# Another order of the work around the scan in the first stage of an adaLN block

## The chip, the cores and the metric

One core of one Trainium2 chip runs the whole program. The metric is the device time in microseconds of one execution, the median of several. The kernel is written with every instruction and every semaphore wait placed by hand: each engine works through its own list in the order in which the code issues it, and an instruction that waits holds everything behind it on that engine.

## What is computed

The input x is 2 sequences of 4096 rows of 512 floats. The reference, cut to what matters:

```python
h = adaln(x); xn = h / norm(h) * 512**0.5 * gamma
q, kv, a = split(xn @ W_qkva.T, 3)                 # 512 columns each
a = sigmoid(a)
y[t] = a[t] * y[t-1] + kv[t]                       # scan along the sequence
x1 = x + gate_a * (q * y)
x2 = adaln(x1)
h = silu(fp4(x2) @ fp4(w_gate).T) * (fp4(x2) @ fp4(w_up).T)   # 1408 columns
out = x1 + gate_f * (fp4(h) @ fp4(w_down).T)
```

`fp4` rounds each block of 16 numbers to eight levels times the block's largest number over 6.

## The kernel before

**Two stages.** Stage one goes through 16 groups of 512 rows (8 of each sequence) and does the attention part; stage two goes through 64 tiles of 128 rows and does the feed-forward part. In stage one the 15 blocks of feed-forward weights (11 of `w_gate` and `w_up`, 4 of `w_down`) are also rounded to fp4, split into two halves and transposed, one block per group, since stage two needs them.

**One group i on TensorE.** For each of four chunks m of 128 columns there are three products, `product_a`, `product_kv` and `product_q` (L1039), 12 matmuls of 512 columns each. Each product has two PSUM banks, used in turn, so product m waits until the reader of product m-2 is done.

**The scan and mix of a chunk on VectorE** (`mix`, L1333 the scan, L1337 the carry, L1339 the product with q): it needs the sigmoid of a (`decays`, ScalarE, L766), kv and q. `mix_ready` counts the L1339 instructions, `state_ready` the scans, `decay_ready` the sigmoids.

**From the mix back to x.** ScalarE splits the four mixes into 16-bit halves (`split_mix`, L773); SyncE transposes them in one DMA (`turn_mix`, L412); ScalarE joins the halves (`join_mix`, L782, four per group); VectorE adds x (`add_x`, L1348, four per group) into `xr`; SyncE stores `xr` (L481), waits for the store, and loads the next group's x into it (L483). All of that for group i-1 is done during group i, by way of one buffer each.

**The input of a group.** VectorE takes statistics (`stats_mean_var`, L1189, L1194); GpSimd makes of them scale and shift (`shifts`); ScalarE applies them (`apply`, L743); GpSimd applies the modulation in `adaln` (L586, L588, four of each per group); ScalarE squares and sums (`squares`, L753); GpSimd takes the root (L591 to L597); ScalarE and VectorE make the halves (`u_hi`, L760, and `u_lo`, L1200), and SyncE transposes them (`turn_u`, L403).

**A block of weights w** passes `w_normalise` (VectorE, L1360 to L1368), `w_steps` (ScalarE, L791), `w_round` (VectorE, L1376, L1379), `w_dequantise` (GpSimd, L620), `w_hi` (ScalarE, L797), `w_lo` (VectorE, L1385), and four transposing DMAs on SyncE (L449). `load_weights(w + 1)` (L424, L425) follows `w_lo(w)`, as all blocks share `w_raw`. The table `W_AT` gives for each step the group and the place in it (-1 to 3) at which it stands; on GpSimd, whose list has no places, the dequantising of every block whose rounding stands in group i comes at the end of group i, behind `adaln(i + 1)` and ahead of `adaln(i + 2)`.

**In group 1** VectorE also takes the maxima of the weights (L1283), which TensorE turns (L995) and spreads (L1000).

**At the end of stage one** the first tiles of stage two are prepared in group 15 (`ffn_stats` L1391, `ffn_apply` L820, `quantise_x` L1404 to L1427, `x_lo` L1435), and `turn_x` (L491) transposes them; the first product of stage two (L1108) waits for that.

Of the kernel before, what the change touches and what calls it, by code (L numbers as in the profile page):

```python
# [59 lines left out]
def adaln_block_kernel(nc, x, w_qkva, gamma, w_gate, w_up, w_down, c, w_mod, out):  # L60
# [23 lines left out]
    with ExitStack() as ctx:  # L84
# [183 lines left out]
        def wait_uT(eng, i):  # L268
# [3 lines left out]
            elif i > 0:  # L272
# [84 lines left out]
        with nc.Block() as block:  # L357
            @block.sync
            def _(sp):
# [358 lines left out]
            def _(act):  # L718
# [137 lines left out]
                def group(i, p, b, first, last):  # L856
# [23 lines left out]
                    weights(-1)  # L880
                    if not more:
                        weights(0)
                        decays(i, 1)
                        split_mix(i, 0)
# [3 lines left out]
                        decays(i, 2)  # L888
                        join_mix(i - 1, (2, 3))
                        split_mix(i, 1)  # L890
                        steps_of_x(0, 0)
                        x_hi(0, 0)
                        ffn_apply(2, 0)
                        decays(i, 3)
                        split_mix(i, 2)
                        steps_of_x(1, 1)
                        x_hi(1, 1)
                        ffn_apply(3, 1)
                        return
                    squares(i + 1, 1 - p)  # L900
                    weights(0)
# [8 lines left out]
                    join_mix(i - 1, (2, 3))  # L910
# [48 lines left out]
            def _(pe):  # L959
# [86 lines left out]
                def product_a(i, p, m):  # L1046
                    if m == 0:
                        wait_uT(pe, i)
                    wait(pe, decay_ready, CH * i + m - 1)
                    product(i, p, m, 2, a_bank, a_ready)  # L1050

                def product_kv(i, p, m):
                    wait(pe, state_ready, CH * i + m - 1)
                    product(i, p, m, 1, kv_bank, kv_ready)

                def product_q(i, p, m):
                    wait(pe, mix_ready, CH * i + m - 1)
                    product(i, p, m, 0, q_bank, q_ready)

                def group(i, p, b, first, last):  # L1060
# [28 lines left out]
                    if i == 1:  # L1089
                        pe.wait_ge(mod_copied, NROW)  # L1090
                        turn_maximum(t_bank[0], col("part_max", 4), wmax_ready, wmax_turned)
                    product_q(i, p, 1)
                    for m in range(2, CH):
                        product_a(i, p, m)
                        if i == 1 and m == 2:
                            spread_maximum(t_bank[0], col("top_diagonal", 4)[0:4, :], wmax_diagonal, wmax_all)
                        product_kv(i, p, m)
                        product_q(i, p, m)
# [70 lines left out]
            def _(dve):  # L1169
# [360 lines left out]
                def group(i, p, b, first, last):  # L1530
# [23 lines left out]
                    if two_more:  # L1554
                        stats_mean_var(i + 2, p)
                    weights(-1)
                    mix(i, p, b, 0, first)
                    if not more:
                        first_stats(0)
                        first_stats(1)  # L1560
# [158 lines left out]
```

## Time and profile before

| what | value |
|---|---|
| median of 3 runs | 1964.21 us (1963.52 to 1964.22) |
| the profiled execution | 1964.21 us |
| its span, first to last instruction | 1962.4 us |
| TensorE busy | 1914.9 us |
| VectorE busy | 1725.8 us |
| GpSimd busy | 1233.3 us |
| granted TensorE clock, mean | 0.991 |

The span is the profiled execution from its first to its last instruction; 1.8 us of the execution lie outside it. Stage one ends, by the last matmul of L1039, at 559.5 us of the span.

### The profile page before, as it was taken

The page shows a single profiled execution, that of the slowest core. Times are in us where ns is not written, and L with a number is a line of the kernel's source. Part 1 is how long each engine was busy: PE and PEld are TensorE (multiplying, and loading weights), DVE is VectorE, ACT ScalarE, POOL GpSimd, SP SyncE. Part 2 cuts the span into 40 slices and gives each one's busy share as a digit, 9 for nine tenths or more (in the row PEclk, how much of TensorE's full clock was granted, in tenths as well). Part 3 has the DMA queues.
Part 4 walks back from the last instruction along what each step waited for, and adds up shares of the span by engine and source line. Part 5 has one row for each costly group of instructions (what it writes and reads, how often), then busy time and mean ns, then how long its engine had stood idle before and what let it go on. Part 6 is the DMA issues. An engine that isn't in the chain of part 4 may idle for free.

```text
span 1962.4 us, 26907 instructions
## 1 busy us (share of the span) xinstructions
PE 1914.9 (98%) x9147; PEld 899.2 (46%) x9147; DVE 1725.8 (88%) x2170; ACT 756.3 (39%) x1013; POOL 1233.3 (63%) x1072
## 2 busy tenths in 40 slices
PE   8999999999969999999999999999999999999998
PEld 3344444444424444444444444444444444444444
DVE  6888787888858999999999999999999999999986
ACT  4565756666533233232323323322332332323221
POOL 1556666666445677677667767766776776776641
PEclk9999999999979999999999999999999999999999
DMA  8968887888762433433343343343334334333323
GB/s 292 295 169 197 189 203 191 220 206 197 182 148 69 99 82 72 94 87 72 85 96 72 76 97 81 73 90 92 73 80 100 73 72 94 86 72 85 90 62 77
DMA packets 487299, 234.98 MB, mean 120 GB/s; under 512 B 425906, under 2 KB 425918, under 8 KB 487236
## 3 DMA queue, kind: packets, MB, share of 16 engines
q1 hardware_dynamic: 487236, 234.17, 49.3%
q8 instruction: 35, 0.57, 0.1%
q14 instruction: 28, 0.23, 0.0%
HBM read 95.43 MB, written 33.57 MB: 66 GB/s over the span
## 4 chain that ended last, share of the span: by engine, by line
PE 70%; DMA 11%; DVE 8%; ACT 3%; issue 3%; SPq 2%; POOL 2%; ACTq 0%; DVEq 0%; POOLq 0%
PE bank L1108 44%; PE bank L1126 15%; PE bank L1130 7%; DMA arena<-arena 6%; DMA x_scratch<-arena 5%; DVE arena L1348 2%; PE bank L1039 2%; ACT arena L782 1%; SPq L449 1%; DVE arena L1333 1%; PE bank L978 1%; ACT arena L797 1%; DVE arena L1339 1%; DVE arena L1200 0%; DMA arena<-in_L_attn_x_dram 0%
## 5 line engine op out<-in xcount | busy, mean ns | idle before, releaser
L1108 PE MATMUL bank<-wgu_hi,arena 128*128 128x512 f16 (+1 forms) x3072 | 871.1, 362 | 19.8 <-DMA arena<-arena 19.4
L1108 PE MATMUL bank<-wgu_lo,arena 128*128 128x512 f16 (+1 forms) x1536 | 556.1, 362 | 0.0
L1039 PE MATMUL bank<-arena,wq_hi 128*128 128x512 f16 x1536 | 458.1, 380 | 7.0 <-DVE arena L1333 7.0
L1108 PEld LDWEIGHTS bank<-wgu_hi,arena 128*128 128x128 f16 x3072 | 301.0, 98 | 330.0 <-issue 23.5
L1039 PE MATMUL bank<-arena,wq_lo 128*128 128x512 f16 x768 | 291.8, 380 | 0.0
L1126 PE MATMUL bank<-wd_hi,arena 128*128 128x512 f16 x693 | 263.7, 380 | 4.4 <-DMA arena<-arena 4.4
L1126 PE MATMUL bank<-wd_lo,arena 128*128 128x512 f16 x693 | 263.7, 380 | 0.0
L1039 PEld LDWEIGHTS bank<-arena,wq_hi 128*128 128x128 f16 x1536 | 149.5, 98 | 191.3 <-DVE arena L1333 12.2
L1108 PEld LDWEIGHTS bank<-wgu_lo,arena 128*128 128x128 f16 x1536 | 150.5, 98 | 154.4 <-issue 1.1
L1442 DVE SCALAR_TENSOR_TENSOR arena<-bank,small,arena 128x512 f32<-128x512 f32 (+1 forms) x192 | 134.0, 699 | 94.2 <-PE bank L1108 94.2
L683 POOL TENSOR_TENSOR arena<-arena 128x512 f32<-128x512 f32 x63 | 153.1, 2430 | 95.4 <-DVE arena L1517 95.4
L827 ACT ACTIVATE arena<-arena 128x512 bf16<-128x512 f32 x64 | 40.3, 629 | 413.8 <-DVE arena L1417 413.8
L641 POOL TENSOR_TENSOR arena<-arena,ln_eps 128x1 f32<-128x1 f32 x64 | 12.5, 195 | 288.8 <-DVE arena L1395 288.8
L848 ACT ACTIVATE arena<-arena 128x1408 f16<-128x1408 f32 (+1 forms) x65 | 88.3, 1359 | 225.2 <-DVE arena L1502 225.2
L652 POOL TENSOR_TENSOR arena<-arena,one_cb 128x512 f32<-128x512 f32 x64 | 163.7, 2557 | 10.2 <-ACT arena L820 10.2
L841 ACT ACTIVATE arena<-bank,small 128x512 f32<-128x512 f32 (+1 forms) x192 | 122.4, 640 | 114.5 <-PE bank L1108 114.5
L1502 DVE TENSOR_TENSOR arena<-arena 128x1408 f32<-128x1408 f32 (+1 forms) x65 | 160.1, 2463 | 2.5 <-POOL arena L673 0.3
L1130 PE MATMUL bank<-wd_hi,arena 128*128 128x512 f16 x693 | 159.9, 379 | 0.0
L654 POOL TENSOR_TENSOR arena<-arena,sbb 128x512 f32<-128x512 f32 x64 | 156.4, 2443 | 5.0
L1495 DVE SCALAR_TENSOR_TENSOR arena<-arena 128x1408 f32<-128x1408 bf16 (+1 forms) x65 | 143.6, 2210 | 0.1
L586 POOL TENSOR_TENSOR arena<-arena,one_ca 128x512 f32<-128x512 f32 x60 | 94.5, 1575 | 56.3 <-ACT arena L743 56.3
L854 ACT ACTIVATE arena<-arena 128x1408 bf16<-128x1408 f32 (+1 forms) x65 | 88.3, 1359 | 84.7 <-DVE arena L1484 84.7
(164 smaller groups left out, 2878.1 us busy)
## 6 DMA issues: line engine op xcount, KB each, us to landing
arena<-in_L_attn_x_dram SPq DMA_DIRECT2D x32, 1024.0 KB, 6.2
arena<-x_scratch SPq DMA_DIRECT2D x128, 256.0 KB, 3.2
x_scratch<-arena SPq DMA_DIRECT2D x16, 1024.0 KB, 8.2
out_dram<-arena SPq DMA_DIRECT2D x64, 256.0 KB, 3.1
arena<-in_L_wmod_dram SPq DMA_DIRECT2D x6, 1024.0 KB, 14.3
arena<-arena SPq DMA_TRANSPOSE x274, 3.5
wgu_hi<-in_L_ffn_w_gate_dram SPq DMA_DIRECT2D x1, 2816.0 KB, 12.0
wgu_lo<-in_L_ffn_w_up_dram SPq DMA_DIRECT2D x1, 2816.0 KB, 19.0
```

The source lines that it names most:

```text
L586: pool.tensor_tensor(u[:, j, :], u[:, j, :], one_ca[:, b, :], ALU.mult).then_inc(ca_ready, 1)
L652: pool.tensor_tensor(xn[p], xn[p], one_cb[:, b, :], ALU.mult).then_inc(f_cb_ready, 1)
L654: pool.tensor_tensor(xn[p], xn[p], sbb[:, b, :], ALU.add).then_inc(f_adaln_ready, 1)
L683: pool.tensor_tensor(gated[p], gated[p], x_res[p], ALU.add).then_inc(x2_ready, 1)
L841: act.activation(h[p][:, at:at + w], g_bank[n][:, 0:w], ACT.Silu, scale=col("gate_scale", B)[:, b:b + 1]).then_inc(silu_gate_ready, 1)
L1039: last = pe.matmul(dst[m % 2][:, :].rearrange("p (j t) -> p j t", j=NJ), w[:, k, at], uT[p][:, half, :, k, :], start=(n == 0), stop=(n == ...
L1108: last = pe.matmul(dst[n][:, 0:w], xT[p][:, half, k, :], wt[:, k, cut], start=(m == 0), stop=(m == 3 * KD - 1))
L1126: pe.matmul(d_bank[p][:, :], hT[p][:, 0, k, :], wt[:, k, :], start=(k == 0 and wt is wd_hi), stop=False)
L1130: last = pe.matmul(d_bank[p][:, :], hT[p][:, 1, k, :], wd_hi[:, k, :], start=False, stop=(k == KF - 1))
L1442: dve.scalar_tensor_tensor(h[p][:, at:at + w], up_bank[n][:, 0:w], col("up_scale", B)[:, b:b + 1], h[p][:, at:at + w], ALU.mult, ALU.mult) ...
L1495: dve.scalar_tensor_tensor(h[p][:, cut], step_h[:, cut], MAGIC, t_h[:, cut], ALU.max, ALU.subtract).then_inc(hq_grid_ready, 1)
L1502: dve.tensor_tensor(blocks(h[p][:, cut]), blocks(h[p][:, cut]), sn_h[p][:, nb].unsqueeze(2).broadcast_to([P, nb.stop - nb.start, BLOCK]), ...
```

## The change

It moves steps of stage one to other places of the same engines' lists, and changes three waits of TensorE into one.

- **Weights.** Blocks 6 to 14 are normalised at the head of group w, rounded after the second mix and finished before its fourth; before, a block was normalised late in group w and finished in group w + 1. Blocks 1 to 5 have places of their own in between, so that the table goes over from the one to the other: block 2's rounding stands in group 3 at place 0, and block 3's also in group 3, at place 3; block 4's is in group 4 at place 2, block 5's in group 5 at place 1.
- **VectorE.** `mix` of chunk 0 comes ahead of the statistics; the first two `add_x` come ahead of `u_lo` and of the mix of chunk 1, the last two ahead of the mix of chunk 2. In group 1 the weights' maxima come behind all four `add_x`.
- **ScalarE.** The joins come earlier to match: two behind `u_hi`, two ahead of the sigmoid of chunk 2.
- **SyncE.** The weights' transposes come behind the store and the load of `xr`, and `load_group` between that store and the wait for it.
- **TensorE.** `product_a` waits for the mix of two chunks earlier; `product_kv` and `product_q` wait for nothing of their own. In group 1 the turning of the maxima comes two products later and their spreading one product later.
- **Group 15** has no weights left and is ordered anew.

```diff
-        W_AT = {0: ((1, 1), (1, 2), (1, 2), (1, 3), (1, 3)), 1: ((2, 0), (2, 1), (2, 1), (2, 2), (2, 2)),
-                2: ((3, -1), (3, 0), (3, 0), (3, 1), (3, 1)), NW - 1: ((NW - 1, 2), (NW - 1, 3), (NW - 1, 3), (NW, 0), (NW, 0))}
+        W_AT = {0: ((1, 1), (1, 1), (1, 2), (1, 3), (1, 3)), 1: ((2, 0), (2, 1), (2, 1), (2, 2), (2, 2)),
+                2: ((2, 3), (3, 0), (3, 0), (3, 1), (3, 1)), 3: ((3, 2), (3, 3), (3, 3), (4, 0), (4, 0)),
+                4: ((4, 1), (4, 2), (4, 2), (4, 3), (4, 3)), 5: ((5, 0), (5, 1), (5, 1), (5, 2), (5, 2))}
-            return W_AT.get(w, ((w, 2), (w + 1, 0), (w + 1, 0), (w + 1, 1), (w + 1, 1)))[step]
+            return W_AT.get(w, ((w, -1), (w, 0), (w, 0), (w, 2), (w, 2)))[step]
...
+                    if i:
+                        turn_mix(i - 1)
+                    if i == NGA - 1:
+                        for t in range(2):
+                            load_normalised(t + 2, t)
+                    if i < NGA - 1:
+                        turn_u(i + 1, 1 - p)
+                    weight_turns(i, -1, 0)
                     if i == 0:
-                        turn_u(1, 1)
                         load_group(3)
                         ffn_rows()
                         load_weights(0)
-                        sp.dma_start(xr, x_group[0]).then_inc(xr_loaded, 16)
-                        return
-                    turn_mix(i - 1)
-                    if i < NGA - 1:
-                        turn_u(i + 1, 1 - p)
-                    weight_turns(i, -1, 1)
-                    if i < NGA - 1:
-                        load_group(i + 3)
                     else:
-                        for t in range(2):
-                            load_normalised(t + 2, t)
-
-                    sp.wait_ge(x1_ready, NJ * i)
-                    sp.dma_start(x1_group[i - 1], xr).then_inc(x1_stored, 16)
-                    sp.wait_ge(x1_stored, 16 * i)
+
+                        sp.wait_ge(x1_ready, NJ * i)
+                        sp.dma_start(x1_group[i - 1], xr).then_inc(x1_stored, 16)
+                        if i < NGA - 1:
+                            load_group(i + 3)
+                        sp.wait_ge(x1_stored, 16 * i)
                     sp.dma_start(xr, x_group[i]).then_inc(xr_loaded, 16)
-                    weight_turns(i, 2, 3)
+                    weight_turns(i, 1, 3)
...
                     squares(i + 1, 1 - p)
-                    weights(0)
                     u_hi(i + 1, 1 - p)
+                    join_mix(i - 1, (0, 1))
                     decays(i, 1)
                     split_mix(i, 0)
-                    join_mix(i - 1, (0, 1))
+                    weights(0)
+                    join_mix(i - 1, (2, 3))
                     weights(1)
                     decays(i, 2)
                     if i + 2 < NGA:
                         apply(i + 2, p)
-                    join_mix(i - 1, (2, 3))
                     split_mix(i, 1)
...
-                    wait(pe, decay_ready, CH * i + m - 1)
+                    wait(pe, mix_ready, CH * i + m - 1)
                     product(i, p, m, 2, a_bank, a_ready)
...
-                    wait(pe, state_ready, CH * i + m - 1)
                     product(i, p, m, 1, kv_bank, kv_ready)
...
-                    wait(pe, mix_ready, CH * i + m - 1)
                     product(i, p, m, 0, q_bank, q_ready)
...
+                    if two_more:
+                        stats_mean_var(i + 2, p)
+                    add_x(i - 1, (0, 1))
+                    u_lo(i + 1, 1 - p)
+                    mix(i, p, b, 1, first)
                     weights(0)
+                    add_x(i - 1, (2, 3))
                     if i == 1:
                         weight_max(2, raw_down[0])
                         weight_max(3, raw_down[1])
-                    u_lo(i + 1, 1 - p)
-                    if i == 1:
                         diagonal(t_bank[0], wmax_turned, wmax_diagonal)
-                    mix(i, p, b, 1, first)
+                    weights(1)
+                    mix(i, p, b, 2, first)
                     if i == 1:
                         weight_scales()
-                    weights(1)
-                    add_x(i - 1, (0, 1))
-                    mix(i, p, b, 2, first)
-                    add_x(i - 1, (2, 3))
                     weights(2)
                     mix(i, p, b, 3, first)
                     weights(3)
```

## Rows read from the trace of the kernel before

**Rows 1.** What TensorE waited for: total us, times, longest.
```profile
PE bank L1108 <- DMA arena<-arena: 19.4, 1, 19.4
PE bank L1039 <- DVE arena L1333: 7.0, 8, 2.0
```
**Rows 2.** GpSimd in order of time, groups 1, 2 and 10: start, duration.
```profile
113.03 1.93 POOL L620 TENSOR_TENSOR arena<-arena 128x1024 f32<-128x1024 f32 x1 [7.37 <-DVE arena L1379]
114.92 1.27 POOL L586 TENSOR_TENSOR arena<-arena,one_ca 128x512 f32<-128x512 f32 x1
...
124.90 1.27 POOL L588 TENSOR_TENSOR arena<-arena,sa 128x512 f32<-128x512 f32 x1
...
381.14 0.19 POOL L591 TENSOR_TENSOR spare<-spare 128x1 f32<-128x1 f32 x1 [3.75 <-ACT arena L753]
```
**Rows 3.** GpSimd's L586 over stage one: nanoseconds least, median, most.
```profile
L586 POOL TENSOR_TENSOR arena<-arena,one_ca x56: 1263/1638/2254, 73.7 to 500.5; 128x512 f32<-128x512 f32 x56
```
**Rows 4.** ScalarE in order of time, groups 1, 2 and 10.
```profile
94.91 1.06 ACT L773 ACTIVATE arena<-arena 128x1024 uint16<-128x1024 uint16 x1 [1.80 <-DMA arena<-arena]
129.32 2.56 ACT L760 ACTIVATE arena<-arena,rnorm 128x512 f16<-128x512 f32 x4 [2.40 <-POOL rnorm L597]
384.90 2.56 ACT L760 ACTIVATE arena<-arena,rnorm 128x512 f16<-128x512 f32 x4 [2.90 <-POOL rnorm L597]
391.07 2.22 ACT L782 ACTIVATE arena<-arena 128x1024 uint16<-128x1024 uint16 x2
```
**Rows 5.** VectorE in order of time, groups 1 to 3, and one pair of group 10.
```profile
92.11 3.08 DVE L1283 TENSOR_REDUCE small<-wd_lo 128x1 f32<-128x2816 f32 x1
108.75 1.28 DVE L1348 TENSOR_TENSOR arena<-arena 128x512 f32<-128x512 f32 x2
121.96 0.75 DVE L1339 SCALAR_TENSOR_TENSOR arena<-bank,ga,arena 128x512 f32<-128x512 f32 x1 [0.51 <-PE bank L1039]
130.08 2.78 DVE L1200 SCALAR_TENSOR_TENSOR arena<-arena,rnorm 128x512 f16<-128x512 f32 x4 [2.83 <-ACT arena L760]
134.15 0.74 DVE L1339 SCALAR_TENSOR_TENSOR arena<-bank,ga,arena 128x512 f32<-128x512 f32 x1
158.57 1.22 DVE L1360 TENSOR_REDUCE arena<-arena 128x64 f32<-128x1024 f32 x1 [4.88 <-DMA arena<-in_L_ffn_w_up_dram]
160.64 1.23 DVE L1368 SCALAR_TENSOR_TENSOR arena<-arena 128x1024 f32<-128x1024 f32 x1
165.07 1.22 DVE L1379 SCALAR_TENSOR_TENSOR arena<-arena 128x1024 f32<-128x1024 bf16 x1
399.74 2.63 DVE L1348 TENSOR_TENSOR arena<-arena 128x512 f32<-128x512 f32 x2
```
**Rows 6.** SyncE's DMA issues in groups 2, 3 and 11: start, time to issue.
```profile
146.68 0.40 SPq L481 DMA_DIRECT2D x_scratch<-arena  x1
158.57 4.84 SPq L412 DMA_TRANSPOSE arena<-arena  x1
411.05 6.99 SPq L412 DMA_TRANSPOSE arena<-arena  x1
```
**Rows 7.** The page, part 6: KB each, median us from issue to landing.
```profile
arena<-in_L_ffn_w_up_dram SPq DMA_DIRECT2D x11, 256.0 KB, 3.2
```
**Rows 8.** The chain that ended last, in groups 10 and 15: start, duration, what.
```profile
371.37 8.67 DMA x_scratch<-arena
...
380.54 9.48 DMA arena<-arena
...
537.80 11.28 DMA arena<-arena
...
567.34 4.36 DMA x_scratch<-arena
```
**Rows 9.** TensorE at its wait in group 1 and at the stage's end: start, duration.
```profile
95.34 0.27 PE L995 MATMUL bank<-ident,small 128*4 128x128 f32 x1 [1.74 <-DVE small L1283]
559.09 0.38 PE L1039 MATMUL bank<-arena,wq_lo 128*128 128x512 f16 x1
578.85 0.58 PE L1108 MATMUL bank<-wgu_hi,arena 128*128 128x512 f16 x1 [19.38 <-DMA arena<-arena]
```

More of the change, by code:

```diff
@@ L879, in group @@
                     decays(i, 0)
-                    weights(-1)
                     if not more:
-                        weights(0)
-                        decays(i, 1)
-                        split_mix(i, 0)
                         join_mix(i - 1, (0, 1))
@@ L887, in group @@
                         ffn_apply(1, 1)
-                        decays(i, 2)
+                        decays(i, 1)
+                        split_mix(i, 0)
+                        weights(0)
                         join_mix(i - 1, (2, 3))
-                        split_mix(i, 1)
                         steps_of_x(0, 0)
                         x_hi(0, 0)
+                        weights(1)
+                        decays(i, 2)
+                        split_mix(i, 1)
+                        weights(2)
                         ffn_apply(2, 0)
+                        steps_of_x(1, 1)
                         decays(i, 3)
                         split_mix(i, 2)
-                        steps_of_x(1, 1)
                         x_hi(1, 1)
                         ffn_apply(3, 1)
+                        weights(3)
                         return
                     squares(i + 1, 1 - p)
-                    weights(0)
                     u_hi(i + 1, 1 - p)
+                    join_mix(i - 1, (0, 1))
                     decays(i, 1)
                     split_mix(i, 0)
-                    join_mix(i - 1, (0, 1))
+                    weights(0)
+                    join_mix(i - 1, (2, 3))
                     weights(1)
@@ L1094, in group @@
                         product_a(i, p, m)
+                        product_kv(i, p, m)
+                        if i == 1 and m == 2:
+                            pe.wait_ge(mod_copied, NROW)
+                            turn_maximum(t_bank[0], col("part_max", 4), wmax_ready, wmax_turned)
+                        product_q(i, p, m)
                         if i == 1 and m == 2:
                             spread_maximum(t_bank[0], col("top_diagonal", 4)[0:4, :], wmax_diagonal, wmax_all)
-                        product_kv(i, p, m)
-                        product_q(i, p, m)
                 groups(group)
@@ L1553, in group @@
                         dve.wait_ge(ffn_rows_kept, 16 * NROW)
-                    if two_more:
-                        stats_mean_var(i + 2, p)
                     weights(-1)
@@ L1558, in group @@
                     if not more:
+                        add_x(i - 1, (0, 1))
                         first_stats(0)
                         first_stats(1)
+                        finish_modulation()
                         weights(0)
-                        finish_modulation()
+                        add_x(i - 1, (2, 3))
                         mix(i, p, b, 1, first)
-                        add_x(i - 1, (0, 1))
                         quantise_x(0, 0)
-                        mix(i, p, b, 2, first)
-                        add_x(i - 1, (2, 3))
                         first_stats(2)
                         x_lo(0, 0)
+                        weights(1)
+                        mix(i, p, b, 2, first)
+                        weights(2)
                         quantise_x(1, 1)
@@ L1573, in group @@
                         first_stats(3)
+                        weights(3)
                         return
+                    if two_more:
+                        stats_mean_var(i + 2, p)
+                    add_x(i - 1, (0, 1))
+                    u_lo(i + 1, 1 - p)
+                    mix(i, p, b, 1, first)
                     weights(0)
+                    add_x(i - 1, (2, 3))
                     if i == 1:
@@ L1578, in group @@
                         weight_max(3, raw_down[1])
-                    u_lo(i + 1, 1 - p)
-                    if i == 1:
                         diagonal(t_bank[0], wmax_turned, wmax_diagonal)
-                    mix(i, p, b, 1, first)
+                    weights(1)
+                    mix(i, p, b, 2, first)
                     if i == 1:
                         weight_scales()
-                    weights(1)
-                    add_x(i - 1, (0, 1))
-                    mix(i, p, b, 2, first)
-                    add_x(i - 1, (2, 3))
                     weights(2)
```

2 lines of the change are left out of this document (removed).

## The prediction

> **What bounds the kernel now.** I read the page first (busy times, as in the table): TensorE is busy for 1914.9 of 1962.4 us, so only what makes it wait, and what ends each of its waits, can matter. The waits of TensorE come next [rows 1]: 19.4 us once, at the hand-over to stage two, and 7.0 us in eight places of stage one, each a kv product that waits for a scan two chunks back. The third view is each engine's instructions in order of time, to see how far behind TensorE the scans are; the fourth the chain that ended last, for what paces the groups.
>
> Twelve products make a group. The third product of group 2 ended when the mix at 121.96 could start [rows 5], and stage one ends at 559.5 [rows 9]; with 2.6 us a product, group 2 begins at 114.1, and the 14 groups from there take (559.5 - 114.1 - 7.0) / 14 = 31.3 us each without their waits, 31.1 without a slow moment of the clock. So group 6 begins at 239.6, group 15 at 528.4, and stage two at 578.85 [rows 9], 50.5 after group 15 began.
>
> The reader is to see two loops behind TensorE. One is `xr`: store, transpose of the mixes, joins, `add_x`, store. In group 10 the chain goes through the store at 371.37 and the transpose at 380.54 [rows 8]; the next group's transpose starts at 411.05 [rows 6], 30.5 us later. It runs just inside 31.1. The other is GpSimd: in group 2, `adaln` could start only as `w_dequantise(0)` ended at 114.96 [rows 2], and `u_hi` came at 129.32 [rows 4]. There the mixes still had some 5 us in hand.
>
> **What the change does, part by part.** The moved instructions cost nothing new; 2170 instructions of VectorE stay. What changes is which loop each is in.
>
> *TensorE's wait.* `product_a(m)` now needs mix m-2: the deadline is one product (2.6) earlier and its condition 0.9 later than the scan's, 3.5 us tighter. At its waits of before, TensorE had none of that in hand. What hides it is an earlier mix; without one it costs 3 to 5 us a wait.
>
> *The long piece common to groups 2 to 5.* `u_lo` and the mix of chunk 1 now stand behind two joins and two `add_x`, which stand behind `u_hi`. From the end of a dequantising to the end of mix 1: `adaln` 114.92 to 126.17 = 11.25 [rows 2]; square and root up to `u_hi` at 129.32 = 3.15 [rows 4]; `u_hi` 2.56; two joins 2.22 [rows 4]; the last `add_x` 0.65 (half of 1.28); `u_lo` and mix 130.08 to 134.89 = 4.8 [rows 5]. Sum 24.6. The upper end: eight of `adaln` at the median 1.64 = 13.1 [rows 3]; root 381.14 to 384.90 = 3.8, with the last square 4.6 [rows 2, 4]; `add_x` 1.3 (half of 2.63) [rows 5]; sum 28.6.
>
> *What stands between that and the next dequantising*, which holds the next `adaln`: normalise 158.57 to 161.87 = 3.3, rounding 2 x 1.22 = 2.45, a pair of `add_x` 1.3 to 2.6 [rows 5], the dequantising 1.9 (2.3 when it shares) [rows 2].
> - Group 2: 24.6 + 3.3 + 1.3 + 2.45 + 1.9 = 33.6 (upper end 39.3).
> - Group 3, block 2: the same without the normalise, 30.3 (36.0).
> - Group 3, block 3: its load stands behind the store, so that `w_normalise(3)` waits, and holds mix 3: from store to data was 146.68 to 158.57 = 11.9 [rows 5, 6]. Then 3.3 + mix 2.1 + 2.45 + 1.9: 21.7 (23).
> - Group 4: `adaln(5)` has been held by the dequantising of block 3. 24.6 + `w_lo` 1.2 + the next block's load 0.9 + 3.2 [rows 7] + 3.3 + 2.1 + 2.45 + 1.9 = 39.7 (44).
> - Group 5: as group 2, 33.6 (39.3).
>
> From dequantising 0 to dequantising 5: 159 to 182; TensorE's own time does not enter, and mix 2 of group 5, which releases group 6, ends with it. I take 167, a third of the way up, since VectorE mostly stands waiting while `adaln` runs.
>
> *Group 1.* The maxima come behind four `add_x`, which wait for the transpose landed at 94.9 [rows 4]. Joins to 97.1, `add_x` 97.8, `u_lo` and mix 1 to 102.5, second pair 103.8, maxima 2 x 3.0 to 109.8 [rows 5]; TensorE turned them at 95.34 before [rows 9]. Queued behind that turn are q(1,2) and all later products. Normalise to 114, mix 2 to 116, scales to 117, rounding to 119.5, dequantising 0 to 121.5; with slower joins and `add_x`, 125.5. I take 123.5, where before had 115.0.
> So group 6 begins at 123.5 + 167 = 290.5 and not at 239.6: +51. Bounds: 121.5 + 159 (+41), 125.5 + 182 (+68).
>
> *Groups 6 to 14.* The weights' four transposes and the next load now lie between the load of `xr` and `turn_mix`, and `u_lo`, mix 1 and the rounding lie between the joins and the second `add_x`. The loop: store to `turn_mix` over exactly this list 11.9 (146.68 to 158.57) [rows 6]; landing 6.8 when nothing is ahead of it (6.79 there), 9.5 beside a 1 MB load [rows 8]; joins 2.2; `add_x` 0.65 to 1.3; `u_lo` and mix 4.8; rounding 2.45; `add_x` pair 1.3 to 2.6. 30.1 to 34.9. `load_group` adds 1 MB to the same queue behind the store, so the low end is not reached: I take 33.0. Nine groups at 33.0 = 297, against 288.8 before (528.4 - 239.6, with most of the 7.0): +8. Bounds: TensorE's 31.1 gives -9, 34.9 gives +25.
>
> *Group 15.* No weights, and the store is out of the way of `turn_x`. Before, its transpose landed at 549.1, and stage two began 29.8 later, of which some 3.5 were the wait for the store at 567.34 [rows 8, 9]. Now the transpose is issued about 9.8 after the group begins (11.9 behind the store, less mix 2), lands 6.8 later, and 29.8 - 3.5 follow: 43 against 50.5. I take -7 (-9 to -5).
>
> *The rest.* Waits take the clock down for a while, a shorter hand-over gives some back; no sum of before settles which is more, so 0, within 3. Stage two is untouched.
>
> Sum: +51 + 8 - 7 = +52. The profiled execution took 1964.21, its span 1962.4, and the median of the runs is the same 1964.21, so 2016.
>
> **A rule and the rows.** The same multiplication on GpSimd takes 1.26 to 2.25 us [rows 3], and a pair of `add_x` 1.28 or 2.63 [rows 5]. The Trainium skill, "SBUF — State Buffer", "SBUF: two separate sides", says that GpSimd and a VectorE instruction with two SBUF inputs share one pair of ports, held by one for its whole instruction; the rows agree in that both lengthen together. By it the pieces where one of the two waits would run at their short times (groups 1 to 5 at +41), those where both work at their long ones (+68).
>
> **Rivals.**
> 1. *The new order keeps ahead.* Group 1's spare time carries over: if `adaln(i + 1)` were not held by a dequantising, mix 1 would come in time. Then the 7.0 go, group 15 gives 7, and some clock comes back: 1949. It decides at a loop of 31.1 us. For it: 30.1 is the low sum of the later loop. Against: in group 4 the held piece alone is 39.7.
> 2. *Only the early groups pay, and less.* The late block 3 is absorbed as TensorE's waits give it time; groups 6 to 14 run at TensorE's pace: half of 51, -9, -7: 1974. For it: in group 2 of before, a held `adaln` cost TensorE nothing. Against: it had 5 us in hand then; now 33.6 has to fit in 31.1.
> 3. *Ports at their long times throughout.* +68 + 25 - 5: 2052 and more. For it: the median of `adaln`. Against: the idle time of VectorE in these loops.
> 4. *The parts cancel*, or the change moves nothing that TensorE waits for: 1964. Against it is the tighter wait.
>
> **Chances.** My forecast (1990 to 2040) 0.52; rival 3 0.14; rival 2 (1968 to 1990) 0.19; rival 1 0.09; rival 4 0.04; slower still 0.02. The range reaches from 1985 to 2055, the lower bounds (+41 - 9 - 9 - 3) and the upper (+68 + 25 - 5 + 3). A change of 0.2% (3.9 us) is about what a measurement of this kernel can tell from none. Faster 0.10, same 0.04, slower 0.86.
>
> **What would show it.** TensorE's waits for L1339 instead of L1333, some 75 us in stage one (7 + 51 + 8, and 9 where `product_a(3)` of group 15 waits for mix 1 at 32 us); the turn of the maxima near 110; group 4 the longest, over 50 us, with GpSimd's `adaln` starting as L620 ends; later groups at 32 to 34; stage two's first product near 630, its wait for `turn_x` under 6. I am wrong if VectorE's mixes are early in groups 2 to 5, if `turn_mix` is not issued some 12 us behind the store, or if stage two changes its pace.

## The result, and the profile after

The changed kernel takes 2019.62 us (median of 4 runs, 2019.25 to 2022.09); the kernel before, on the same chip, takes 1963.87 (1962.53 to 1964.22). The ratio is 1.0288, with a 95% interval of 1.027 to 1.0306: 56 us slower. The forecast was 2016. The profiled execution took 2025.72, its span is 2023.9; that is 6 us above the median, so lengths from its trace are compared with the span of before, 61.5 us less, and not with the medians.

What TensorE waited for up to 700 us comes first, which is stage one and the first of stage two (total us, times, longest). It answers to [rows 1].
```profile
PE bank L1041 <- DVE arena L1339: 61.3, 24, 12.5
PE bank L997 <- DVE small L1283: 10.8, 1, 10.8
PE bank L1108 <- DVE arena L1442: 5.0, 1, 5.0
```
Before there were 19.4 us at the hand-over and 7.0 in stage one. Now the hand-over's wait is gone, and stage one has 61.3 us of waits for mixes (L1339) and 10.8 for the maxima. Up to stage two that makes some 44 us more of waiting. TensorE is also busy for 14.8 us longer over the same products (621.6 against 606.8 us, from 44 us on), as its granted clock was lower: 0.92 in groups 2 to 5 where before had 1.00, and 0.98 in groups 6 to 14 where before had 0.99. The next rows are TensorE in order of time: the turn of the maxima, the first products of groups 4 and 5, the first product of group 15, its last late one, and stage two's first product; they answer to [rows 9].
```profile
112.11 0.37 PE L997 MATMUL bank<-ident,small 128*4 128x128 f32 x1 [10.83 <-DVE small L1283]
...
192.84 0.59 PE L1041 MATMUL bank<-arena,wq_hi 128*128 128x512 f16 x2 [1.31 <-DVE arena L1339]
...
246.27 0.59 PE L1041 MATMUL bank<-arena,wq_hi 128*128 128x512 f16 x2 [0.98 <-DVE arena L1339]
...
592.25 0.59 PE L1041 MATMUL bank<-arena,wq_hi 128*128 128x512 f16 x2 [0.97 <-DVE arena L1339]
...
628.21 1.03 PE L1041 MATMUL bank<-arena,wq_hi 128*128 128x512 f16 x2 [12.49 <-DVE arena L1339]
...
638.03 0.38 PE L1108 MATMUL bank<-wgu_hi,arena 128*128 128x512 f16 x1 [0.16 <-DMA arena<-arena]
```
Stage two begins at 638.03 and not at 578.85. That is 59.2 of the 61.5 us of the spans; 2.3 are left for stage two, which has one wait of 5.0 us (L1442) where before had 0.4, and one of 2.5 (L1126) where before had 4.4. So stage one must be divided up. The starts of GpSimd's dequantisings mark the groups (here blocks 0 to 5, 10 and 11; [rows 2] hold the first one of before):
```profile
123.73 1.93 POOL L620 TENSOR_TENSOR arena<-arena 128x1024 f32<-128x1024 f32 x1 [2.42 <-DVE arena L1379]
...
156.99 1.93 POOL L620 TENSOR_TENSOR arena<-arena 128x1024 f32<-128x1024 f32 x1 [3.62 <-DVE arena L1379]
...
186.00 2.31 POOL L620 TENSOR_TENSOR arena<-arena 128x1024 f32<-128x1024 f32 x1 [7.71 <-DVE arena L1379]
...
210.17 1.93 POOL L620 TENSOR_TENSOR arena<-arena 128x1024 f32<-128x1024 f32 x1 [4.36 <-DVE arena L1379]
...
248.60 1.93 POOL L620 TENSOR_TENSOR arena<-arena 128x1024 f32<-128x1024 f32 x1 [4.36 <-DVE arena L1379]
...
281.89 1.93 POOL L620 TENSOR_TENSOR arena<-arena 128x1024 f32<-128x1024 f32 x1 [3.62 <-DVE arena L1379]
...
442.21 2.31 POOL L620 TENSOR_TENSOR arena<-arena 128x1024 f32<-128x1024 f32 x1 [7.71 <-DVE arena L1379]
...
478.60 2.97 POOL L620 TENSOR_TENSOR arena<-arena 128x1408 f32<-128x1408 f32 x1 [5.12 <-DVE arena L1379]
```
Block 0 starts at 123.73 against 113.03 in before, 10.7 later. From there to block 5 the starts are 33.3, 29.0, 24.2, 38.4 and 33.3 apart, 158.2 in all. Group 3 of the table holds the rounding of two blocks, and 53.2 us lie between the dequantisings 1 and 3. On TensorE the long group that comes of it is group 4: it begins at 192.84, and group 5 at 246.27, 53.4 us later. From block 6 on, the starts are 32.3 to 32.6 apart, 33.8 up to the last gate and up block, and 36.4 to 36.8 up to a down block (442.21 to 478.60 is the first of these), 34.6 for the last.

What paces the later groups is the chain that ended last, here from the store of `xr` in group 7 to that in group 8 (start, duration, what). [rows 8] hold the same loop of before.
```profile
346.31 5.12 DMA x_scratch<-arena
...
351.45 0.37 SPq L483
...
352.88 1.24 SPq L450
...
358.88 6.75 DMA arena<-arena
...
368.52 2.77 DVE arena L1200 x4
...
375.58 3.04 DVE arena L1348 x2
...
378.63 5.28 DMA x_scratch<-arena
```
The reader is to see SyncE between 351.45 and 358.88: reload of `xr`, two loads of weights, four transposes (L450), and only then the turn of the mixes, 12.6 us behind the store. It lands 6.75 later. The joins, `u_lo`, mix 1, the rounding and the last pair of `add_x` follow, and the next store goes out 32.3 us after this one. With a down block the same chain reads (a later piece of the same view):
```profile
482.14 5.14 DMA x_scratch<-arena
...
488.73 2.19 SPq L450
...
492.44 3.51 SPq L450
...
497.38 6.76 DMA arena<-arena
...
518.71 5.32 DMA x_scratch<-arena
```
Its four transposes (two of them shown) are issued from 488.73 to 497.28, 8.6 us where the others took 5.9; what follows the issue of the turn is longer too, by 1.6 us, most of it in rounding and additions; the group takes 36.6.

### The profile page after: what moved, and what is told of

Same layout as the page of the kernel before. It is cut to its first block, busy times and chain, and to the rows that moved or that the text cites. A ratio compares the mean times of both kernels' runs of the same rounds, so it can differ in the third digit from the quotient of the medians.

```text
span 2023.9 us, 26908 instructions
## 1 busy us (share of the span) xinstructions
PE 1927.6 (95%) x9147; PEld 900.0 (44%) x9147; DVE 1707.8 (84%) x2170; ACT 760.2 (38%) x1013; POOL 1202.6 (59%) x1072
## 4 chain that ended last, share of the span: by engine, by line
PE 65%; DVE 12%; DMA 8%; POOL 4%; issue 4%; SPq 4%; ACT 3%; ACTq 0%; DVEq 0%; POOLq 0%
PE bank L1108 42%; PE bank L1126 14%; PE bank L1130 7%; DMA arena<-arena 4%; SPq L450 3%; DMA x_scratch<-arena 2%; DVE arena L1200 2%; DVE arena L1348 2%; POOL arena L588 1%; ACT arena L782 1%; DVE arena L1333 1%; POOL arena L586 1%; DVE arena L1376 1%; PE bank L1041 1%; DVE arena L1339 1%
## 5 line engine op out<-in xcount | busy, mean ns | idle before, releaser
L1041 PE MATMUL bank<-arena,wq_hi 128*128 128x512 f16 x1536 | 468.2, 387 | 62.5 <-DVE arena L1339 61.3
L1041 PE MATMUL bank<-arena,wq_lo 128*128 128x512 f16 x768 | 296.7, 386 | 0.0
L1126 PE MATMUL bank<-wd_hi,arena 128*128 128x512 f16 x693 | 263.7, 380 | 2.5 <-DMA arena<-arena 2.5
L1126 PE MATMUL bank<-wd_lo,arena 128*128 128x512 f16 x693 | 263.6, 380 | 0.0
L1442 DVE SCALAR_TENSOR_TENSOR arena<-bank,small,arena 128x512 f32<-128x512 f32 (+1 forms) x192 | 134.3, 701 | 88.2 <-PE bank L1108 82.9
L1348 DVE TENSOR_TENSOR arena<-arena 128x512 f32<-128x512 f32 x64 | 63.3, 1009 | 65.7 <-ACT arena L782 65.7
## 6 DMA issues: line engine op xcount, KB each, us to landing
wgu_hi<-in_L_ffn_w_gate_dram SPq DMA_DIRECT2D x1, 2816.0 KB, 12.6
```

What stands on the lines that cost most here:

```text
L1041: last = pe.matmul(dst[m % 2][:, :].rearrange("p (j t) -> p j t", j=NJ), w[:, k, at], uT[p][:, half, :, k, :], start=(n == 0), stop=(n == ...
L1126: pe.matmul(d_bank[p][:, :], hT[p][:, 0, k, :], wt[:, k, :], start=(k == 0 and wt is wd_hi), stop=False)
L1348: dve.tensor_tensor(xr[:, j, :], mix_rows[j % 2], xr[:, j, :], ALU.add).then_inc(x1_ready, 1)
L1442: dve.scalar_tensor_tensor(h[p][:, at:at + w], up_bank[n][:, 0:w], col("up_scale", B)[:, b:b + 1], h[p][:, at:at + w], ALU.mult, ALU.mult) ...
```

## The experiments

There are twelve further kernels. The kernel before ran beside each set of them, and the ratios below are to it. Lengths in us "by ratio" are differences of two ratios times 1964. Line numbers shift by a few lines from kernel to kernel.

**TensorE's wait by itself.** Before with only this of the change:
```diff
-                    wait(pe, decay_ready, CH * i + m - 1)
+                    wait(pe, mix_ready, CH * i + m - 1)
                     product(i, p, m, 2, a_bank, a_ready)
```
and the waits of `product_kv` and `product_q` taken out.

> The kernel before with TensorE's one wait of the changed kernel (a on the mix two chunks back, none on kv and q). My theory: the loops that pace the groups do not pass through TensorE, so a deadline 3.5 us earlier is paid once or twice, not at each wait: 3 to 9 us over before, 1967 to 1973. Rival, the wait itself is the price: 3 to 5 us at each of some 20 waits, 2020 and more.

Measured: 1967.37 us, ratio 1.0006 (0.9996 to 1.0015). Its waits are these.
```profile
PE bank L1106 <- DMA arena<-arena: 16.2, 1, 16.2
PE bank L1039 <- DVE arena L1337: 13.9, 10, 3.2
```
Against [rows 1] stage one waits 6.9 us more and the hand-over 3.2 less, and the total is the same within the interval. That is less than the 3 to 9 us I expected: a deadline 3.5 us earlier costs next to nothing while the mixes come as in before.

**After with TensorE's three waits of before.** The reverse edit.

> The changed kernel with the three waits of before on TensorE. My theory: the mixes come as late as with the change, since they are paced by GpSimd and SyncE; 0 to 8 us come back, 2012 to 2020. Rival, the wait is the price: most of the 56 us come back, under 1985.

Measured: 2026.33 us, 1.0307 (1.029 to 1.0325): nothing is given back. The bound is the arrival of the mixes, not the semaphore that TensorE looks at.

**After with before's places of the weight steps.**
```diff
-            return W_AT.get(w, ((w, -1), (w, 0), (w, 0), (w, 2), (w, 2)))[step]
+            return W_AT.get(w, ((w, 2), (w + 1, 0), (w + 1, 0), (w + 1, 1), (w + 1, 1)))[step]
```
and the entries of `W_AT` as in before.

> The changed kernel with the weights at the places of before (the table alone undone). Rival 2 of my prediction and the theory that the table is the price: no second dequantising in group 3 and none late in group 4, so some 30 us or more come back, under 1995. My theory of the loops: a block that is rounded and finished in the next group puts its last step behind that group's second pair of additions too, and the loops get longer, not shorter: 2030 to 2080.

Measured: 2080.62 us (2 runs), 1.0582 (1.0561 to 1.0603), at the upper end of my 2030 to 2080. The order of instructions without the new table costs twice what both cost together. Its chain in the later groups (start, duration, what):
```profile
346.60 5.29 DMA x_scratch<-arena
...
352.87 6.40 DMA arena<-in_L_ffn_w_up_dram
...
386.43 5.48 DMA x_scratch<-arena
```
The next block's load stands behind the store, VectorE stands at that block's normalise, which in this table comes ahead of mix 3, and the squares, `u_hi`, `u_lo` and the additions all follow: 39.8 us a group.

**Before with the new places.** The reverse: only the table and the rule of the change.

> The kernel before with the changed table of the weights' places alone. The table as the price: the double dequantising of group 3 holds adaln(5) and the time is 2000 or more. My theory that the price needs both, the late dequantising and u_lo standing behind the joins: u_lo goes ahead as soon as its input is there, so 10 to 25 us over before, 1974 to 1989.

Measured: 2008.21 us (2 runs), 1.0214 (1.0193 to 1.0234). This missed what I had expected of it (at most 1989): the table alone costs 42 of the 56 us. Its chain in the later groups:
```profile
329.75 4.37 DMA x_scratch<-arena
...
335.10 6.58 DMA arena<-in_L_ffn_w_up_dram
...
341.70 1.23 DVE arena L1361
...
360.18 2.75 DVE arena L1349 x2
...
362.95 4.32 DMA x_scratch<-arena
```
With the low half at place 2, the next load is issued only behind the store, and the normalise that waits for it opens the next group's VectorE work, ahead of both `add_x` pairs that release the next store: 33.2 us. I had looked at this load in the early groups alone. The first groups show their own loss: between the turns of the mixes of groups 1 and 5 lie 150 us where before had 130.

**The maxima ahead of the first additions.** After with
```diff
+                    if i == 1:
+                        weight_max(2, raw_down[0])
+                        weight_max(3, raw_down[1])
                     add_x(i - 1, (0, 1))
```
and without them at their later place.

> After, with the last two of the four weight maxima moved in group 1 from behind the second pair of residual additions to ahead of the first pair; nothing else. Theory: the turn of maxima on TensorE, which came at 112.1 in after behind a wait of 10.8 us, comes back near 95 to 100, the first dequantisation ends near 115 instead of 125.7, and since the chain of groups 2 to 5 starts from there the whole kernel is 5 to 10 us shorter than after: 2010 to 2015, ratio to before 1.023 to 1.026. Rival: the start is not what the later groups hang on (they are paced by their own loop and catch up), so the time stays within 2 us of after's 2019.6.

Measured: 2016.46 us, 1.0254 (1.0237 to 1.0271), by ratio 6.7 us less than after. TensorE turns the maxima at 101.50 without a wait, and block 0 follows:
```profile
116.69 1.94 POOL L620 TENSOR_TENSOR arena<-arena 128x1024 f32<-128x1024 f32 x1 [2.42 <-DVE arena L1379]
```
7.0 us ahead of after; the distances between the blocks stay the same up to block 6 and within 1.2 us behind it, so the start moves all of stage one. Its median is 1.5 us above what I had given in us, its ratio inside what I had given as ratio.

**GpSimd's modulation halved.** After with the second of its two operations on each chunk (the addition of the shift) left out for the groups from 1 on; so its output lacks the shift.

> After, with the addition of the shift left out of the modulation on GpSimd in every group (four of its eight whole-tile operations per group go, so the output is not the reference's); all orders and places as in after. Theory: in groups 2 to 5 the chain runs through dequantisation and modulation on GpSimd, so four or five times some 5.2 us go (18 to 26 us); in the groups after that SyncE's round of transfers (turn of the mix, transposes of the weight, load of the next one) sets the period near 32.4 and nothing goes: 1994 to 2002, ratio 1.015 to 1.020. Rival: GpSimd paces all groups, then 60 us or more go and the time falls below 1965. Other rival: GpSimd paces none, then the time stays within 3 us of 2019.6.

Measured: 2013.79 us, 1.0242 (1.0224 to 1.0259), by ratio 9 us less and not 18 to 26. In the later groups nothing goes, as expected. In groups 2 to 5 a full 5.3 us go once, between the dequantisings of blocks 3 and 4, and 0 to 1.5 in the others. The chain behind the dequantising of block 1 says why:
```profile
155.34 1.95 POOL arena L618
...
160.57 1.21 SPq L450
...
165.92 7.28 DMA arena<-arena
```
From the dequantising a second path leads over high half, low half, the four transposes and the turn of the mixes to the same joins. It was 1.0 us shorter there than the one through the modulation (from the dequantising to `u_lo` 20.8 us, and 21.8 in after). Two chains of nearly one length bound these groups, and cutting one shows the other. My prediction had only the one through the modulation.

**The transposes behind the next turn of the mixes.** After, blocks 6 and up:
```diff
                     if i:
                         turn_mix(i - 1)
+                    if i > 6:
+                        turn_weights(i - 1)
```
with `turn_weights` holding the four transposes that `weight_turns` issued in the group before.

> After, but from the block of group 6 on, the four transposes of a weight block are issued behind the next group's turn of the mix instead of ahead of it; the load of the next block and all other orders stay. Theory: in groups 6 to 14 the period is set by the round on SyncE's queue, in which the turn of the mix stands 5.2 to 8.4 us behind those four issues; taken out of it the period falls from 32.4 (36.7 in the three down blocks) to TensorE's own 31.1 to 31.5, 19 to 25 us in all, with groups 2 to 5 unchanged: 1995 to 2001, ratio 1.015 to 1.019. Rival: the period is set by the chain through VectorE and ScalarE (rounding, normalising, mixing) whatever SyncE does, then the time stays within 4 us of 2019.6 or rises, since the transposes now come later.

Measured: 2011.53 us, 1.0226 (1.0209 to 1.0243), by ratio 12 us less and not 19 to 25. The groups with gate and up blocks keep 32.1 us, the down blocks 35.8:
```profile
345.92 5.11 DMA x_scratch<-arena
...
352.01 6.59 DMA arena<-in_L_ffn_w_up_dram
358.62 1.23 DVE arena L1367
...
377.85 5.31 DMA x_scratch<-arena
```
It is again a second chain of nearly the same length: store, then the load of the weights behind it, then VectorE's work up to the next store. Both chains begin with SyncE's wait for the landed store. Not all of the 12 us come from these groups: in the traces stage two begins 13.2 us earlier than in after, and 5 of them are in group 15, where the turn of the mixes no longer stands behind the transposes of the last block and TensorE's late wait falls from 12.5 to 7.1 us.

**The last group's order by itself.** Before with the changed kernel's order of ScalarE, VectorE and SyncE in group 15:
```diff
                     if not more:
+                        add_x(i - 1, (0, 1))
                         first_stats(0)
                         first_stats(1)
-                        weights(0)
                         finish_modulation()
+                        weights(0)
+                        add_x(i - 1, (2, 3))
                         mix(i, p, b, 1, first)
-                        add_x(i - 1, (0, 1))
...
```
and so on.

> Before, with after's order of ScalarE, VectorE and SyncE in the last group alone (group 15); table, waits and all other groups stay before's. Theory: the hand-over to stage two, 50.5 us from the last group's start in before with TensorE idle 19.4 us ahead of stage two's first product, shortens by 5 to 10 us, since the first two tiles' modulation and scales come earlier while the last group's own products wait little more: 1955 to 1960, ratio 0.995 to 0.998. Rival: what ended the wait of 19.4 us is bound to the last mix and not to the order of the tail, then the time stays within 2 us of 1964; or the residual additions now ahead of the second mix delay TensorE by as much as is gained, then it is slower by up to 5 us.

Measured: 1969.42 us, 1.0014 (1.0004 to 1.0024): 2.7 us slower, so no gain, as the rival had it. TensorE's waits there:
```profile
563.23 1.03 PE L1042 MATMUL bank<-arena,wq_hi 128*128 128x512 f16 x2 [10.07 <-ACT arena L766]
...
584.34 0.58 PE L1111 MATMUL bank<-wgu_hi,arena 128*128 128x512 f16 x1 [9.42 <-DMA arena<-arena]
```
The 19.4 us of [rows 1] are split into 10.1 ahead of the group's own product and 9.4 at the hand-over. On TensorE group 15 takes 54.6 us here, where before had 50.5. In after the last weight block is out of group 15 as well. The run with the new places in before's order has that alone: its group 15 takes 51.2 us (572.03 to 623.25), with 20.0 us of wait at the hand-over. So neither the order nor the place of the last block shortens the group by itself; after has both, and SyncE's new order with them, and takes 45.8.

**Load and transposes ahead of the wait for the store.** After, from group 6 on:
```diff
+                        if i > 5:
+                            weight_turns(i, 1, 3)
                         sp.wait_ge(x1_stored, 16 * i)
                     sp.dma_start(xr, x_group[i]).then_inc(xr_loaded, 16)
-                    weight_turns(i, 1, 3)
+                    if i < 6:
+                        weight_turns(i, 1, 3)
```

> After, but from group 6 on SyncE issues the load of the next weight block and the four transposes of this one ahead of its wait for the landed store of the residual rows (and the reload of that tile) instead of behind it; nothing else. Theory, from the chain of after and from the run with the transposes issued late: two chains of nearly the same length, store landing (5.2 us) then transposes and turn of the mix, and store landing then weight load and normalisation, set the 32.4 us of a group. Both hold the 5.2 us of the store. With the issues ahead of it some 2 us of a group go (they then wait for the low half of the block instead), down to TensorE's 31.1 to 31.5: 9 groups by 1 to 2 us, 10 to 18 us in all: 2002 to 2010, ratio 1.018 to 1.023. Rival: the reload of the residual tile, now behind six issues, comes late for the next additions and takes the place of what was removed: within 3 us of after (ratio 1.027 to 1.030).

Measured: 2027.51 us, 1.031 (1.0293 to 1.0327). It is not faster than after; its ratio is the higher one, though the intervals overlap. The chain:
```profile
388.79 0.58 SPq L485
...
389.48 11.11 DMA arena<-arena
```
The turn of the mixes is issued earlier, but the reload of `xr`, 1 MB, now stands right ahead of it (L485), and takes 6.8 us to land, to 395.6. The turn lands 5.0 behind that, at 400.6, 11.1 after its issue where after had 6.75. The place of the loss was another than both my theory and my rival named: not the additions but the turn paid for the reload.

**No catch-up.** After with every block but the first and the last one group later, at the same places within the group:
```diff
-            return W_AT.get(w, ((w, -1), (w, 0), (w, 0), (w, 2), (w, 2)))[step]
+            return W_AT.get(w, ((w + 1, -1), (w + 1, 0), (w + 1, 0), (w + 1, 2), (w + 1, 2)))[step]
```
with entries for block 0 (as in after) and block 14 (end of group 14 and start of 15) alone.

> After, with every weight block but the first and the last prepared one group later, at the same places inside the group as after's rule for the later blocks; so no group holds parts of two blocks, which groups 3 to 5 of after do to catch up by one group. Theory: groups 2 to 5, which take 158 us in after, fall to the steady period of 32.4 to 33, some 130, while the last block is late at the hand-over to stage two by 5 to 15 us: 17 to 25 us less than after in all, 1995 to 2003, ratio 1.015 to 1.020; GpSimd's modulation does not bound these groups. Rival: groups 2 to 5 are long since dequantisation and modulation lie behind each other on GpSimd in the chain whatever the block's number, so the first groups stay at 35 us or more and only the hand-over changes: 2019 or above.

Measured: 2002.67 us, 1.0185 (1.0168 to 1.0202), by ratio 20 us less than after. The dequantisings of blocks 1 to 4 are now evenly spaced, 33.2 apart; the first and the last of the five:
```profile
122.84 1.93 POOL L618 TENSOR_TENSOR arena<-arena 128x1024 f32<-128x1024 f32 x1 [2.42 <-DVE arena L1377]
...
252.23 2.31 POOL L618 TENSOR_TENSOR arena<-arena 128x1024 f32<-128x1024 f32 x1 [5.06 <-DVE arena L1377]
```
These 129.4 us end one place earlier in the list than the 158.2 of after, so TensorE's own times compare better: its groups 2 to 5 take 133.7 us (124.05 to 257.7) where after's take 160.3 (125.05 to 285.3). Of these 26.6 us group 15 gives back 10.6, as it takes 56.4 where after's takes 45.8. So most of the length of these groups came from preparing two blocks in group 3, one of them behind a load that stood behind the store; what is left, 33.2 us a group against TensorE's 31.1, is the order's.

**Queue and maxima.** After with the maxima early, the transposes behind the next turn, and the load (alone) ahead of the wait for the store.

> After with three changes together: the last two maxima ahead of the first residual additions (as in the run with early maxima), transposes behind the next turn of the mix (as in the run with the turn first) and the next block's load issued ahead of the wait for the landed store. Theory: with both chains of the later groups shortened the nine groups run at TensorE's pace of 31.1 to 31.5 (308 us fall to 280 to 287) and the start gains 7 us: 28 to 35 us less than after, 1985 to 1993, ratio 1.010 to 1.015, still slower than before, since groups 2 to 5 remain. Rival: a third chain (add, mix and rounding on VectorE) is as long, then the gain is that of the earlier runs together, 15 us or less (ratio 1.020 or above).

Measured: 1990.38 us, 1.0125 (1.0108 to 1.0142), by ratio 25 us less than with the maxima alone. In the later groups with gate and up blocks the chain that ended last is TensorE itself (a window of 36 us of it; it goes on from 301.9 to 431.6 without a break):
```profile
365.95 36.26 PE bank L1051 x168
```
They take 30.7 or 30.8 us each from store to store, and those with down blocks, where the chain goes through VectorE and the loads of weights again, 32.0 to 33.3.

**All three repairs.** The same with the blocks one group later, and the queue's order from group 2 on.

> After with all three repairs: maxima early in group 1, no catch-up of the weight blocks (each one group later), and SyncE's load ahead of the wait for the landed store with the transposes behind the next turn of the mix, now from group 2 on. Theory: the three parts of the loss add up and nothing else of weight is left. The run with queue and maxima measured 1.0125; no catch-up alone took 1.0288 to 1.0185, some 20 us; and the groups 2 to 5, which without the catch-up still took 33.2 us each, now go at TensorE's 30.7 as the later ones did, another 6 to 10 us. So 26 to 30 us less than 1.0125: 1960 to 1972, ratio 0.997 to 1.003, level with before. Rival: the parts are not independent (what one removes the other already removed), then 10 us or less are gained and the ratio stays at 1.007 or above.

Measured: 1961.77 us over 11 runs, 0.9995 (0.9986 to 1.0004). Level with before. What TensorE waited for in stage one, and then the chain in the middle of stage one:
```profile
PE bank L1049 <- DVE arena L1347: 20.8, 6, 13.2
```
```profile
262.84 137.27 PE bank L1049 x636
```
13.2 of the 20.8 us are in group 15. The second line is a window as well: TensorE is the chain from 143.3 to 459.5, which is from group 2 up to the down blocks.

The whole loss is accounted for, by ratio and in this order: maxima 6.7, SyncE's order in groups 6 and up 25.3, catch-up together with SyncE's order in groups 2 to 5 25.5, in sum 57.5 of 56.6. The terms depend on the order in which they are taken (without the catch-up alone it was 20 us). No version beat before measurably.

## Why the prediction came out as it did

The sign and the place were right: the new loops do not fit under TensorE's 31.1 us, stage two starts late by nearly all of the loss, and the forecast was 3.6 us below the median. But the terms of the sum did not all measure what they said. Misses of both signs partly cancel, and the closeness of the total is in part luck.

- *Group 1.* Forecast: the maxima turned near 110, dequantising 0 ended at 123.5. Measured 112.1 and 125.7, 2.2 later than taken and just past the upper bound given. All of it is there at the first join, which I had at 94.9, where before's transpose landed, and which began at 97.1. The run with the maxima early shows that the whole stage hangs on it, 6.7 us. (In TensorE's list the turning comes three products later and the spreading two, and not two and one.)
- *Groups 2 to 5* were over-sized. I took 167 between dequantising 0 and 5, a third of the way between 159 and 182; measured are 158.2, just under the low sum. Piece by piece the low sums say 33.6, then 52.0 for the two of group 3, 39.7 and 33.6, and the blocks are 33.3, 53.2, 38.4 and 33.3 apart. The forecast of a group 4 of over 50 us on TensorE came true with 53.4. What failed is the step up from the low sum. These rows of GpSimd and VectorE, in time, show why:
```profile
251.84 2.17 POOL L588 TENSOR_TENSOR arena<-arena,sa 128x512 f32<-128x512 f32 x1
...
255.33 1.27 POOL L588 TENSOR_TENSOR arena<-arena,sa 128x512 f32<-128x512 f32 x1
```
```profile
251.65 1.23 DVE L1385 TENSOR_TENSOR arena<-arena 128x1024 f16<-128x1024 f32 x1 [1.10 <-ACT arena L797]
```
At most one operation in eight is long, the one that meets VectorE's low half of the weights; here it is 0.9 longer, and VectorE's instruction has 1.04 to run when it starts. The Trainium skill, "SBUF — State Buffer", "SBUF: two separate sides", has whichever of the two starts first hold the shared ports for its whole instruction; the rows agree. By that rule the prediction had the short end (+41) for pieces in which the other engine waits, and I did not follow it far enough: while GpSimd modulates, VectorE has hardly anything to do. Together with group 1, group 6 begins at 283.9 by the end of dequantising 5 (TensorE's own first product of it at 285.3) and not at 290.5, +44 for +51.
- *Groups 6 to 14* were under-sized. I took 33.0 for all nine, 297 and +8. Measured: 308.3 (592.25 less 283.9), +19.6. The five with gate and up blocks take 165.4, up to TensorE's first product of group 11 at 449.3: 33.1 each, as the sum has it. The loop is the one I named: the turn is issued 12.6 behind the store (forecast 11.9) and lands 6.75 later (6.8). What failed is the pricing of all nine by one block. Down blocks are 1408 wide, their transposes take 8.6 to issue, and the four groups with them take 143.0, 11 more than four at 33.0. No term of the sum had them, though the code says that four blocks are such. (The upper end of the loop adds up to 34.75 and not 34.9, which makes that bound +24.) I also did not see that a second loop, through the load of the weights, was as long; so the remedy that follows from my sum (the transposes out of the way) brought 12 us, where both loops cut brought 25, and I was as blind to that loop when I expected at most 25 us of the table alone, which cost 42.
- *Group 15.* Forecast 43 (−7), measured 45.8 (592.25 to 638.03), −4.7. The turn of the mixes was issued 10.7 after the group began (forecast 9.8), as the transposes of a down block stand ahead of it; it landed 7.8 later (6.8), and 27.3 followed (26.3). The product that waits for mix 1 waited 12.5 and not 9. The wait at the hand-over went, as forecast.
- *TensorE's wait.* I priced a tighter wait at 3 to 5 us each where no earlier mix hides it. By itself it costs 1.2 us, in an interval that includes zero; undoing it in after brings nothing. The 61.3 us of waits for L1339 with 10.8 for the maxima are near the 75 forecast.
- *Stage two.* "Untouched" holds to 2.3 us.

Sum: +44.3 + 19.6 − 4.7 = +59.2 measured in the trace, +52 forecast. Of the rivals, the first (ahead of 31.1) falls with the loop of 32.3; it needs the repairs of the last run, and then it gives level, not faster. The second (half of the early loss, nothing later) falls with groups 6 to 14 at +19.6. The third falls with the short times in the groups 2 to 5. The fourth falls with the result.

## What to carry to other kernels

When a hand-written order is moved, follow each loop from one store to the next through every queue it crosses, and price it with the widest shape that passes through it, not the commonest. Look for the second loop that is nearly as long: three experiments here cut the named chain and got about half of its price or nothing, and only cutting both brought the groups back to TensorE's pace. Two halves of one change can each cost more, or nearly as much, alone than together (order alone 114 us, places alone 42, both 56), so neither half's price can be read from the whole.

## What was not expected of the hardware

The turn of the mixes lands behind what was issued ahead of it on SyncE's queue, though they share no data: it took 6.75 us from issue to landing when the reload of `xr` had been issued 7.4 us ahead of it, and 11.1 when it had been issued 0.7 us ahead, 5.0 behind the reload's landing. The store of `xr` shows the same: 8.67 us in before [rows 8], where the load of a group was issued 0.75 us ahead of it (370.62), and 5.12 in after, where that load is issued behind it. The Trainium skill, "DMA: Bandwidth & Descriptors", "Queues, rings and completion order", says that each DMA engine takes descriptors in the order of its ring, which these landings agree with. So the place of a transfer right behind one of 1 MB is a cost of its own, apart from the time to issue it.

The issue of a transpose on SyncE is not one fixed time: 1.24 to 1.73 us for the four of a gate and up block, 1.29 to 3.51 for the four of a down block, and for the turn of the mixes 4.9 in after and 7.0 in before [rows 6], where the reload of `xr` had been issued right ahead of it.
